# Attention and depthwise convolution on one core: projection of both quads in eight tiles, four score banks, one batch scaled by ScalarE, taps of two batch pairs in turn

## The chip, the cores and the metric

One core of a Trainium2 chip. The metric is the device time of one execution in microseconds (us), lower is better.

## What is computed

Eight images of 16x16 positions with 64 channels go through a self-attention layer and then a depthwise 3x3 convolution without its centre tap, each with its input added. Cut from the reference:

```python
f = xf @ Wf + bf                     # xf: (8, 256, 64), Wf and Wg: (64, 8)
g = xf @ Wg + bg
hh = xf @ Wh + bh
attn = softmax(einsum('bnd,bmd->bnm', g, f), axis=-1)
o = einsum('bnm,bmc->bnc', attn, hh) @ Wo + bo
x = gamma * o + xf                   # back to (8, 16, 16, 64)
...
k = kernel * mask                    # centre tap set to 0
out = conv(x, k, 'SAME', depthwise) + x
```

## The kernel before, in words

Everything is fp32 and lives on the chip from the first load to the last store. Channels lie on partitions: batch pair j (batches 2j and 2j+1) takes 128 partitions, 64 for each. Two quads of four batches share the first stage.

`project(q, w)` (lines 392 to 402) makes f (w=0) or g (w=1) of quad q: four matmuls with 64 rows and 32 columns of the array each, one per batch. A batch with an even number reads partitions 0 to 63 and one with an odd number 64 to 127; `strip(i)` gives the 32 output partitions, so that a quad uses four of the eight 64x32 tiles and the other quad the other four. Each f and g is kept four times in its strip, as high and low parts: ScalarE (ACT) writes `masked` in `mask_high` (line 215), VectorE (DVE) writes `split` in `split_low` (line 280). `make_weights` multiplies Wh by Wo, scaled by gamma in `keep_weights`; `make_values(j)` gives the values of a batch pair, copied by `keep_values` on ACT.

For batch i then: `score(i)` on TensorE (PE), two matmuls into one PSUM bank; `row_max(i)` on DVE; `exponentiate(i)` on ACT, two Exp with their row sums; `invert(i)` on DVE; `normalise(i)` on GpSimd (POOL, line 184), two scalings into `weights`; `flip(i)` on PE, four transposes; `keep_flip(i)`, a copy of 128x512 by ACT for batches 3, 5, 6 and 7, by DVE for the others. For pair j: `mix(j)` on PE, `residual(j)` on DVE, which writes the padded image `y`; then the eight outer taps. `convolve(j)` does four (pairs 0 and 1) or six (pairs 2 and 3) of them on PE with diagonal matrices, half into the bank of `mix(j)` (`straight`), half into another (`crossed`); `tap(j, n)` (line 310) does the rest on DVE, each reading and writing `acc`. `add_straight(j)` adds the first half from PSUM, `uncross(j)` on ACT copies the second with its two halves exchanged, and `add_crossed(j)` on POOL (for pair 3 `add_last_crossed` on DVE) makes the result, stored by a DMA.

There are eight PSUM banks. Scores use three in turn, so `score(i)` waits for `exponentiate(i-3)`; `mix(2)` uses the bank of `mix(0)` and waits for `add_straight(0)`; `mix(3)` that of `score(1)`. The input comes in two loads on SyncE's queue: the weights of f and g with pairs 0 and 1 (line 158), and pairs 2 and 3 (line 159). ACT's queue loads `pack_a` and `pack_b`. Seven matmuls on a constant keep PE at work until the data is there (line 489).

The order on each engine is written out by hand: one list of calls per engine, run strictly in turn, with semaphores between engines. On PE (lines 488 to 524) that list is:

```python
project(0, 0); project(0, 1); project(1, 0); make_weights(); project(1, 1)
score(0); score(1); score(2); make_values(0); make_values(1); make_values(2)
score(3); score(4); make_values(3); flip(0); flip(1); score(5); score(6)
flip(2); score(7); flip(3); mix(0); mix(1); flip(4); flip(5)
convolve(0); convolve(1); flip(6); flip(7); mix(2); mix(3); convolve(2); convolve(3)
```

Of the kernel before, what the change touches and what calls it, by code (L numbers as in the profile page):

```python
# [34 lines left out]
ALU = mybir.AluOpType  # L35
# [40 lines left out]
def attention_then_depthwise(nc, x, pack_a, pack_b, out):  # L76
    with ExitStack() as ctx:  # L77
# [5 lines left out]

        bank = [ctx.enter_context(nc.psum_tensor(f"bank{i}", [P, 512], F32)) for i in range(8)]

        score_bank = bank[0:3]
        flip_bank = bank[3:5]
        mix_bank = [bank[5], bank[6], bank[5], bank[1]]
        crossed_bank = [bank[7], bank[2], bank[0], bank[7]]
        fg_bank = [bank[4:6], bank[6:8]]  # L90
        weight_bank = bank[3]
        value_bank = bank[3:7]
# [34 lines left out]
        inv_set, weights_set, flip_psum = sem("inv_set"), sem("weights_set"), sem("flip_psum")  # L127
# [39 lines left out]
        @block.gpsimd  # L167
        def _(pool):
            nc.gpsimd.memset(ones[:], 1.0).then_inc(ones_set, 1)
            pool.wait_ge(ones_set, 1)  # L170
            nc.gpsimd.affine_select(ident[:], ones[:], pattern=[[-1, P]], compare_op=ALU.is_equal, fill=0.0,
                                    base=0, channel_multiplier=1).then_inc(ident_set, 1)
            nc.gpsimd.memset(wv[:], 0.0).then_inc(wv_zero, 1)
            nc.gpsimd.memset(y[:], 0.0).then_inc(pads_set, 1)

            pool.wait_ge(ident_set, 1)
            nc.gpsimd.tensor_tensor(eye[:], ident[:, 0:C], ident[:, C:P], ALU.add).then_inc(eye_set, 1)
            pool.wait_ge(eye_set, 1)
            pool.wait_ge(pa_in, 16)
            for n, t in enumerate(OUTER[:PE_DIAGS]):  # L180
                nc.gpsimd.tensor_scalar(tap_diag[:, n, :], eye[:], pa[:, TAP + t:TAP + t + 1], 1.0,
                                        ALU.mult, ALU.mult).then_inc(tap_set, 1)

            def normalise(i):
                pool.wait_ge(inv_set, i + 1)
                for h in range(HALF):
                    nc.gpsimd.tensor_scalar(weights[:, i, h, :], expd[:, i, h, :], inv_sum[:, i, h:h + 1], 1.0,  # L187
                                            ALU.mult, ALU.mult).then_inc(weights_set, 1)
# [12 lines left out]
            normalise(5)  # L201
            normalise(6)
            normalise(7)
            add_crossed(0)
            add_crossed(1)
            add_crossed(2)

        @block.scalar
        def _(act):
# [4 lines left out]

            def mask_high(q, w):

                act.wait_ge(fg_psum, 2 * q + w + 1)
                nc.scalar.activation(masked[:, q, w, :], fg_bank[q][w][:, 0:N], ACT.Identity,  # L218
                                     scale=pa[:, IS_LO_F + w:IS_LO_F + w + 1],
                                     bias=pa[:, BF_LO + w:BF_LO + w + 1]).then_inc(masked_set, 1)  # L220
# [14 lines left out]
            def exponentiate(i):  # L235
                act.wait_ge(max_set, i + 1)
                for h in range(HALF):
                    last = nc.scalar.activation(expd[:, i, h, :], score_bank[i % 3][:, N * h:N * h + N], ACT.Exp,  # L238
                                                bias=neg_max[:, i, h:h + 1], accum_out=row_sum[:, i, h:h + 1])
                    last.then_inc(exp_set, 1)  # L240

            def keep_flip(i):
                act.wait_ge(flip_psum, i + 1)
# [17 lines left out]
            keep_values(1)  # L261
            exponentiate(2)
            exponentiate(3)
            exponentiate(4)
            keep_values(2)
            keep_values(3)
            exponentiate(5)
            keep_flip(3)
            exponentiate(6)
            exponentiate(7)  # L270
            keep_flip(5)
            uncross(0)
            uncross(1)
            keep_flip(6)
# [4 lines left out]
        def _(dve):  # L279
# [5 lines left out]

            def row_max(i):
                dve.wait_ge(score_psum, i + 1)
                nc.vector.tensor_reduce(neg_max[:, i, :], score_bank[i % 3][:].rearrange("p (h m) -> p h m", h=HALF),  # L288
                                        AX_X, ALU.max, negate=True).then_inc(max_set, 1)

            def invert(i):
# [64 lines left out]
            invert(3)  # L356
            keep_flip(1)
            row_max(5)
            keep_flip(2)
            invert(4)  # L360
            row_max(6)
            row_max(7)
            invert(5)
            residual(0)
            tap(0, 0)
            residual(1)
            tap(0, 1)
            invert(6)
            tap(0, 2)
            invert(7)  # L370
            tap(0, 3)
            keep_flip(4)
            add_straight(0)
            tap(1, 0)
            tap(1, 1)
            tap(1, 2)
            tap(1, 3)
            add_straight(1)
            residual(2)
# [9 lines left out]

        @block.tensor  # L390
        def _(pe):
            def project(q, w):

                if w == 0:
                    pe.wait_ge(x_in[q], 16)
                col = (WF, WG)[w]
                for i in range(QUAD * q, QUAD * (q + 1)):
                    rows = slice(C * (i % PAIR), C * (i % PAIR) + C)
                    at = slice(STACK * strip(i), STACK * strip(i) + STACK)
                    last = nc.tensor.matmul(fg_bank[q][w][at, 0:N], wx[rows, col:col + STACK], xc[rows, i // PAIR, :],  # L400
                                            start=True, stop=True)
                last.then_inc(fg_psum, 1)

# [21 lines left out]

            def score(i):
                pe.wait_ge(split_set, 2 * (i // QUAD) + 2)
                if i >= 3:
                    pe.wait_ge(exp_set, 2 * (i - 2))
                rows = slice(STACK * strip(i), STACK * strip(i) + STACK)  # L430
                f, g = split[rows, i // QUAD, 0, :], split[rows, i // QUAD, 1, :]
                for h in range(HALF):
                    last = nc.tensor.matmul(score_bank[i % 3][:, N * h:N * h + N], g[:, P * h:P * h + P], f, start=True, stop=True)  # L433
                last.then_inc(score_psum, 1)

            def flip(i):
                pe.wait_ge(weights_set, 2 * (i + 1))
                if i < 2:
                    pe.wait_ge(value_set, i + 1)
                else:  # L440
# [25 lines left out]
            def convolve(j):  # L466
                pe.wait_ge(y_set, j + 1)
                if j == 0:
                    pe.wait_ge(tap_set, PE_DIAGS)
                    pe.wait_ge(split_set, 2 * QUADS)  # L470
                elif j == 1:
                    pe.wait_ge(exp_set, 2 * 6)
                elif j == 2:
# [39 lines left out]
            mix(0)  # L513
            mix(1)
# [48 lines left out]
```

## Time and profile before

| what | value |
|---|---|
| median of two runs | 31.21 us (31.1 and 31.32) |
| the profiled execution | 30.48 us |
| its span, first to last instruction | 28.7 us |
| granted TensorE clock, mean of the span | 0.979 of full speed |
| busy: PE, DVE, ACT, POOL | 22.8, 20.0, 16.9, 14.3 us |

All times in the trace count from the first instruction of the profiled execution. A span is shorter than the time of its execution, here by 1.8 us. An instruction's duration reaches from its start to the end of its last write; the next one on the same engine often starts before that, so that the step from start to start is the share of the engine that an instruction takes. The shown ends of matmuls are modelled. A float32 matmul leaves two records, one for each of its passes.

### The profile page before, as it was taken

The numbers are of one execution on the slowest core, as the hardware profiler recorded it, in microseconds if no ns is written. First come the engines' busy times: TensorE is split into PE (matmuls) and PEld (weight loads), VectorE is DVE, ScalarE is ACT, GpSimd is POOL, SyncE is SP. The second block draws the span as 40 slices with busy tenths as digits, with TensorE's granted clock in tenths as the row PEclk, the third lists the DMA queues.
The fourth block names the chain that finished last, engine by engine and source line by source line (L and its number), as shares of the span: only waits on it lengthen the run. The fifth ranks groups of instructions, "written<-read, shape, count | busy, mean of one in ns | idle before, by whom it ended". The sixth has DMA issues, their size and how long they took to land.

```text
span 28.7 us, 650 instructions
## 1 busy us (share of the span) xinstructions
PE 22.8 (79%) x223; PEld 13.8 (48%) x223; DVE 20.0 (70%) x47; ACT 16.9 (59%) x54; POOL 14.3 (50%) x34
## 2 busy tenths in 40 slices
PE   0899999949946799999999999999996999900000
PEld 0332244338923597768563767577370767200000
DVE  0000000696999997999999999999999998579000
ACT  0059506999699999999999925789900006300000
POOL 2899059800005995990668739999004500450000
PEclk9999999999999999999999999999999999999965
DMA  0059930000000000000000000000050014002350
GB/s 0 0 77 306 367 106 0 0 0 0 0 0 0 0 0 0 0 0 0 23 0 0 0 0 0 0 0 0 0 182 0 0 66 140 0 0 76 107 182 0
DMA packets 1090, 1.17 MB, mean 41 GB/s; under 512 B 256, under 2 KB 832, under 8 KB 1088
## 3 DMA queue, kind: packets, MB, share of 16 engines
q1 hardware_dynamic: 864, 1.08, 11.3%
q10 hardware_dynamic: 224, 0.06, 0.9%
q8 instruction: 2, 0.03, 0.5%
HBM read 0.62 MB, written 0.52 MB: 40 GB/s over the span
## 4 chain that ended last, share of the span: by engine, by line
DVE 46%; PE 30%; ACT 9%; issue 4%; DVEq 2%; ACTq 0%
DVE acc L317 15%; PE bank L489 11%; PE bank L483 9%; DVE neg_max L288 8%; DVE flipped L297 7%; ACT expd L238 7%; DVE acc L324 4%; DVE y L304 4%; PE bank L433 4%; DVE split L283 3%; PE bank L422 2%; PE bank L400 2%; ACT masked L218 2%; PE bank L444 2%; DVEq L77 2%
## 5 line engine op out<-in xcount | busy, mean ns | idle before, releaser
L187 POOL TENSOR_SCALAR weights<-expd,inv_sum 128x256 f32<-128x256 f32 x16 | 8.0, 516 | 5.6 <-DVE inv_sum L293 5.6
L238 ACT ACTIVATE expd<-bank,neg_max 128x256 f32<-128x256 f32 x16 | 7.4, 498 | 0.3 <-DVE neg_max L288 0.3
L283 DVE SCALAR_TENSOR_TENSOR split<-bank,pa,masked 128x256 fp32r<-128x256 f32 x4 | 1.7, 476 | 5.3 <-ACT masked L218 5.3
L288 DVE TENSOR_REDUCE neg_max<-bank 128x2 f32<-128x512 f32 x8 | 5.2, 677 | 0.3 <-PE bank L433 0.3
L483 PE MATMUL bank<-y,tap_diag 64*64 64x256 f32 x40 | 4.8, 380 | 0.3 <-DVE y L304 0.3
L484 PE MATMUL bank<-y,tap_diag 64*64 64x256 f32 x40 | 4.8, 380 | 0.0
L444 PE MATMUL bank<-ident,weights 128*128 128x128 f32 x32 | 4.7, 281 | 0.0
L317 DVE SCALAR_TENSOR_TENSOR acc<-y,pa,acc 128x256 f32<-128x256 f32 x8 | 4.3, 536 | 0.1
L193 POOL TENSOR_TENSOR result<-uncrossed,acc 128x256 f32<-128x256 f32 x3 | 2.3, 778 | 4.0 <-ACT uncrossed L249 2.1
L462 PE MATMUL bank<-flipped,values 128*64 128x256 f32 x32 | 4.1, 388 | 0.0
L444 PEld LDWEIGHTS bank<-ident,weights 128*128 128x128 f32 x32 | 3.4, 141 | 1.2 <-POOL weights L187 1.0
L433 PE MATMUL bank<-split 32*128 32x256 f32 x16 | 2.9, 322 | 1.2 <-ACT expd L238 0.8
L489 PE MATMUL bank<-const-bfloat16-1.0 128*128 128x512 bf16 x7 | 3.1, 613 | 0.8 <-PEq L555 0.8
L238 ACT ACTIVATION_READ_ACCUMULATOR expd<-bank,neg_max 128x1 f32 x16 | 3.7, 229 | 0.0
L483 PEld LDWEIGHTS bank<-y,tap_diag 64*64 64x64 f32 x40 | 2.7, 133 | 1.9 <-DVE y L304 0.8
L248 ACT COPY uncrossed<-bank 64x256 f32<-64x256 f32 x3 | 1.1, 368 | 3.6 <-PE bank L484 3.5
L433 PEld LDWEIGHTS bank<-split 32*128 32x128 f32 x16 | 1.8, 182 | 2.5 <-DVE split L283 1.4
L218 ACT ACTIVATE masked<-bank,pa 128x256 fp32r<-128x256 f32 x4 | 2.0, 560 | 1.3 <-PE bank L400 1.3
L462 PEld LDWEIGHTS bank<-flipped,values 128*64 128x64 f32 x32 | 2.1, 136 | 1.5 <-ACT flipped L244 0.4
L297 DVE COPY flipped<-bank 128x512 f32<-128x512 f32 x4 | 2.7, 681 | 0.1
L484 PEld LDWEIGHTS bank<-y,tap_diag 64*64 64x64 f32 x40 | 2.7, 133 | 0.0
L244 ACT COPY flipped<-bank 128x512 f32<-128x512 f32 x4 | 2.2, 587 | 0.6 <-PE bank L444 0.6
(30 smaller groups left out, 25.3 us busy)
## 6 DMA issues: line engine op xcount, KB each, us to landing
out<-result SPq DMA_DIRECT2D x4, 128.0 KB, 1.7
wx<-ahead_x SPq DMA_DIRECT2D x1, 288.0 KB, 2.7
wx<-ahead_x SPq DMA_DIRECT2D x1, 256.0 KB, 3.0
pb<-pack_b ACTq DMA_DIRECT2D x1, 48.2 KB, 3.2
pa<-pack_a ACTq DMA_DIRECT2D x1, 8.5 KB, 2.9
```

The lines of the kernel that those rows point to most:

```text
L187: nc.gpsimd.tensor_scalar(weights[:, i, h, :], expd[:, i, h, :], inv_sum[:, i, h:h + 1], 1.0, ALU.mult, ALU.mult).then_inc(weights_set, 1)
L218: nc.scalar.activation(masked[:, q, w, :], fg_bank[q][w][:, 0:N], ACT.Identity, scale=pa[:, IS_LO_F + w:IS_LO_F + w + 1], bias=pa[:, BF_LO ...
L238: last = nc.scalar.activation(expd[:, i, h, :], score_bank[i % 3][:, N * h:N * h + N], ACT.Exp, bias=neg_max[:, i, h:h + 1], accum_out=row ...
L288: nc.vector.tensor_reduce(neg_max[:, i, :], score_bank[i % 3][:].rearrange("p (h m) -> p h m", h=HALF), AX_X, ALU.max, negate=True).then_i ...
L297: nc.vector.tensor_copy(flipped[:, i].rearrange("p h n -> p (h n)"), flip_bank[i % 2][:]).then_inc(dve_flipped, 1)
L317: nc.vector.scalar_tensor_tensor(acc[:, j], tap_view(j, t), pa[:, TAP + t:TAP + t + 1], acc[:, j] if n else tap_view(j, CENTRE), ALU.mult, ...
L433: last = nc.tensor.matmul(score_bank[i % 3][:, N * h:N * h + N], g[:, P * h:P * h + P], f, start=True, stop=True)
L444: last = nc.tensor.transpose(flip_bank[i % 2][:, N * k + P * h:N * k + P * h + P], weights[:, i, h, P * k:P * k + P], ident[:])
L462: last = nc.tensor.matmul(mixed(j)[C * b:C * b + C], values[:, i, k, :], flipped[:, i, k, :], start=(k == 0), stop=(k == HALF - 1))
L483: nc.tensor.matmul(straight(j)[rows], tap_diag[rows, direct, :], tap_view(j, OUTER[direct])[rows], **flags)
L484: last = nc.tensor.matmul(crossed(j)[other], tap_diag[rows, cross, :], tap_view(j, OUTER[cross])[rows], **flags)
L489: nc.tensor.matmul(bank[0][:], unit[:, 0:P], unit, start=True, stop=True)
```

## The change

- `project(w)` makes f (then g) of all eight batches in one go, on all eight 64x32 tiles, and waits for both loads of x. `make_weights` comes behind both. `mask_high` waits for f or g of all batches.
- Scores use four banks: the fourth is bank 7, in which g of quad 1 lay, so `score(3)` waits for all four splits, and `score(i)` from 4 on for `exponentiate(i-4)`. `score(5)` stands right behind `score(4)`, `score(6)` and `score(7)` together ahead of `flip(2)`. The banks of `mix(3)` and of all crossed halves change with it, and `convolve(0)` waits for `exponentiate(4)`.
- `normalise(6)` moves from POOL to ACT, behind `keep_flip(5)` and ahead of `uncross(0)`. `flip(6)` waits for it there.
- ACT does `keep_values(2)` ahead of `exponentiate(4)`. DVE does `row_max(6)` and `invert(4)` ahead of `keep_flip(2)`, and the taps of pairs 0 and 1 in turn.

The diff, cut to its core:

```diff
-        score_bank = bank[0:3]
+        score_bank = [*bank[0:3], bank[7]]
         flip_bank = bank[3:5]
-        mix_bank = [bank[5], bank[6], bank[5], bank[1]]
-        crossed_bank = [bank[7], bank[2], bank[0], bank[7]]
+        mix_bank = [bank[5], bank[6], bank[5], bank[7]]
+        crossed_bank = [bank[0], bank[1], bank[2], bank[0]]
...
             normalise(5)
-            normalise(6)
             normalise(7)
...
-                act.wait_ge(fg_psum, 2 * q + w + 1)
+                act.wait_ge(fg_psum, w + 1)
...
+            def normalise(i):
+                act.wait_ge(inv_set, i + 1)
+                for h in range(HALF):
+                    nc.scalar.activation(weights[:, i, h, :], expd[:, i, h, :], ACT.Copy, scale=inv_sum[:, i, h:h + 1]).then_inc(act_weights_set, 1)
...
             exponentiate(3)
+            keep_values(2)
             exponentiate(4)
-            keep_values(2)
             keep_values(3)
...
             keep_flip(5)
+            normalise(6)
             uncross(0)
...
             row_max(5)
+            row_max(6)
+            invert(4)
             keep_flip(2)
-            invert(4)
-            row_max(6)
             row_max(7)
             invert(5)
             residual(0)
             tap(0, 0)
             residual(1)
+            invert(6)
             tap(0, 1)
-            invert(6)
+            tap(1, 0)
+            invert(7)
             tap(0, 2)
-            invert(7)
+            tap(1, 1)
+            keep_flip(4)
             tap(0, 3)
-            keep_flip(4)
+            tap(1, 2)
             add_straight(0)
-            tap(1, 0)
-            tap(1, 1)
-            tap(1, 2)
             tap(1, 3)
             add_straight(1)
...
-            def project(q, w):
+            def project(w):
 
                 if w == 0:
-                    pe.wait_ge(x_in[q], 16)
+                    for q in range(QUADS):
+                        pe.wait_ge(x_in[q], 16)
                 col = (WF, WG)[w]
-                for i in range(QUAD * q, QUAD * (q + 1)):
+                for i in (0, 5, 1, 4, 2, 7, 3, 6):
...
                 pe.wait_ge(split_set, 2 * (i // QUAD) + 2)
-                if i >= 3:
-                    pe.wait_ge(exp_set, 2 * (i - 2))
+                if i == 3:
+                    pe.wait_ge(split_set, 2 * QUADS)
+                elif i >= 4:
+                    pe.wait_ge(exp_set, 2 * (i - 3))
...
             def flip(i):
-                pe.wait_ge(weights_set, 2 * (i + 1))
+                if i == 6:
+                    pe.wait_ge(act_weights_set, 2)
+                else:
+                    pe.wait_ge(pool_weights_set, 2 * (i + 1 - (i > 6)))
...
-            project(0, 0)
-            project(0, 1)
-            project(1, 0)
+            project(0)
+            project(1)
             make_weights()
-            project(1, 1)
             score(0)
...
             score(4)
+            score(5)
             make_values(3)
             pe.wait_ge(ident_set, 1)
             flip(0)
             flip(1)
-            score(5)
             score(6)
+            score(7)
             flip(2)
-            score(7)
             flip(3)
```

Three places in the order of instructions. First TensorE's queue from the warm-up to the weights, before (L400 is the projection, `x_in0` and `x_in1` are the semaphores of the two loads):

```order
1 L489 MATMUL bank<-const-bfloat16-1.0 128x512 x7
2 L400 MATMUL bank<-wx 32x256 [waits x_in0]
3 L400 MATMUL bank<-wx 32x256 x7
4 L400 MATMUL bank<-wx 32x256 [waits x_in1]
5 L400 MATMUL bank<-wx 32x256 x3
6 L409 MATMUL bank<-pb 64x64 [waits pb_in]
```

and in the changed kernel (L407 is the projection now):

```order
1 L501 MATMUL bank<-const-bfloat16-1.0 128x512 x7
2 L407 MATMUL bank<-wx 32x256 [waits x_in1,x_in0]
3 L407 MATMUL bank<-wx 32x256 x15
4 L416 MATMUL bank<-pb 64x64 [waits pb_in]
5 L417 MATMUL bank<-pb 64x1
```

The wait for the second load has moved from the ninth projection matmul to the first, and all sixteen stand ahead of the weights.

Second, ScalarE's queue from the last Exp on (L248 and L249 of before are the two halves of `uncross`, L253 and L254 now; L244 is `keep_flip`, L249 now):

```order
 L238 ACTIVATE expd,row_sum<-bank,neg_max 128x256 x4
-L244 COPY flipped<-bank 128x512
-L248 COPY uncrossed<-bank 64x256
-L249 COPY uncrossed<-bank 64x256
-L248 COPY uncrossed<-bank 64x256
-L249 COPY uncrossed<-bank 64x256
-L244 COPY flipped<-bank 128x512 x2
...
+L249 COPY flipped<-bank 128x512
+L245 ACTIVATE weights<-expd,inv_sum 128x256 x2
...
+L249 COPY flipped<-bank 128x512 x2
```

The two scalings of batch 6 (L245) now stand ahead of `uncross(0)`, and so ahead of the two copies of batches 6 and 7 behind it.

Third, VectorE's queue from `residual(1)` on, before (L304 `residual`, L317 `tap`, L293 `invert`, L297 `keep_flip(4)`, L324 `add_straight`):

```order
21 L304 SCALAR_TENSOR_TENSOR y<-bank,bias_y,wx 128x16x16 [waits mix_psum]
22 L317 SCALAR_TENSOR_TENSOR acc<-y,pa,acc 128x256 [waits conv_step]
23 L293 RECIPROCAL inv_sum<-row_sum 128x2 [waits exp_set]
24 L317 SCALAR_TENSOR_TENSOR acc<-y,pa,acc 128x256 [waits conv_step]
25 L293 RECIPROCAL inv_sum<-row_sum 128x2 [waits exp_set]
26 L317 SCALAR_TENSOR_TENSOR acc<-y,pa,acc 128x256 [waits conv_step]
27 L297 COPY flipped<-bank 128x512 [waits flip_psum]
28 L324 TENSOR_TENSOR acc<-bank,acc 128x256 [waits conv_psum,conv_step]
29 L317 SCALAR_TENSOR_TENSOR acc<-y,pa 128x256 [waits y_set]
30 L317 SCALAR_TENSOR_TENSOR acc<-y,pa,acc 128x256 [waits conv_step] x3
31 L324 TENSOR_TENSOR acc<-bank,acc 128x256 [waits conv_psum,conv_step]
```

and in the changed kernel (L310 `residual`, L323 `tap`, L299 `invert`, L303 `keep_flip(4)`, L330 `add_straight`):

```order
21 L310 SCALAR_TENSOR_TENSOR y<-bank,bias_y,wx 128x16x16 [waits mix_psum]
22 L299 RECIPROCAL inv_sum<-row_sum 128x2 [waits exp_set]
23 L323 SCALAR_TENSOR_TENSOR acc<-y,pa,acc 128x256 [waits conv_step]
24 L323 SCALAR_TENSOR_TENSOR acc<-y,pa 128x256 [waits y_set]
25 L299 RECIPROCAL inv_sum<-row_sum 128x2 [waits exp_set]
26 L323 SCALAR_TENSOR_TENSOR acc<-y,pa,acc 128x256 [waits conv_step] x2
27 L303 COPY flipped<-bank 128x512 [waits flip_psum]
28 L323 SCALAR_TENSOR_TENSOR acc<-y,pa,acc 128x256 [waits conv_step] x2
29 L330 TENSOR_TENSOR acc<-bank,acc 128x256 [waits conv_psum,conv_step]
30 L323 SCALAR_TENSOR_TENSOR acc<-y,pa,acc 128x256 [waits conv_step]
31 L330 TENSOR_TENSOR acc<-bank,acc 128x256 [waits conv_psum,conv_step]
```

Three taps of pair 1 have moved ahead of `add_straight(0)`, where the tap behind another is always one of the other pair.

## Rows read from the trace of the kernel before

**Rows 1.** Page: busy tenths of VectorE and ScalarE in 40 equal slices.

```profile
DVE  0000000696999997999999999999999998579000
ACT  0059506999699999999999925789900006300000
```

**Rows 2.** Chain that ended last: start and length in us, work.

```profile
0.82 3.06 PE bank L489 x7
```

**Rows 3.** Timeline of PE, projection: start, length, line, operation, shapes, records, idle before.

```profile
3.82 0.64 PE L400 MATMUL bank<-wx 64*32 64x256 f32 x8
...
4.26 0.64 PE L400 MATMUL bank<-wx 64*32 64x256 f32 x16
```

**Rows 4.** Timeline of ACT: first masks, then from the last Exp on.

```profile
4.58 1.02 ACT L218 ACTIVATE masked<-bank,pa 128x256 fp32r<-128x256 f32 x2 [1.31 <-PE bank L400]
...
17.08 0.59 ACT L244 COPY flipped<-bank 128x512 f32<-128x512 f32 x1 [0.57 <-PE bank L444]
18.14 0.37 ACT L248 COPY uncrossed<-bank 64x256 f32<-64x256 f32 x1 [0.47 <-PE bank L484]
18.53 0.36 ACT L249 COPY uncrossed<-bank 64x256 f32<-64x256 f32 x1
...
19.78 1.07 ACT L244 COPY flipped<-bank 128x512 f32<-128x512 f32 x2
```

**Rows 5.** Timeline of DVE, from residual(1) to residual(2) and (3).

```profile
16.00 0.47 DVE L304 SCALAR_TENSOR_TENSOR y<-bank,bias_y,wx 128x256 f32<-128x256 f32 x1
16.39 0.47 DVE L317 SCALAR_TENSOR_TENSOR acc<-y,pa,acc 128x256 f32<-128x256 f32 x1
...
16.89 0.48 DVE L317 SCALAR_TENSOR_TENSOR acc<-y,pa,acc 128x256 f32<-128x256 f32 x1
...
17.41 0.58 DVE L317 SCALAR_TENSOR_TENSOR acc<-y,pa,acc 128x256 f32<-128x256 f32 x1
17.92 0.68 DVE L297 COPY flipped<-bank 128x512 f32<-128x512 f32 x1
18.52 0.41 DVE L324 TENSOR_TENSOR acc<-bank,acc 128x256 f32<-128x256 f32 x1
...
19.56 0.83 DVE L317 SCALAR_TENSOR_TENSOR acc<-y,pa,acc 128x256 f32<-128x256 f32 x1
...
21.80 0.87 DVE L304 SCALAR_TENSOR_TENSOR y<-bank,bias_y,wx 128x256 f32<-128x256 f32 x2
```

**Rows 6.** Timeline of PE: end of mix(1), flip(4), flip(6), mix(2), mix(3), convolve(2).

```profile
15.24 0.61 PE L462 MATMUL bank<-flipped,values 128*64 128x256 f32 x4
15.79 0.33 PE L444 MATMUL bank<-ident,weights 128*128 128x128 f32 x1
...
18.86 1.09 PE L444 MATMUL bank<-ident,weights 128*128 128x128 f32 x8
19.89 2.15 PE L462 MATMUL bank<-flipped,values 128*64 128x256 f32 x16
20.95 1.08 PE L462 MATMUL bank<-flipped,values 128*64 128x256 f32 x8
22.33 0.43 PE L483 MATMUL bank<-y,tap_diag 64*64 64x256 f32 x1 [0.30 <-DVE y L304]
```

**Rows 7.** Timeline: DMA issues of the second load and of pack_b.

```profile
1.22 0.43 SPq L159 DMA_DIRECT2D wx<-ahead_x  x1
1.23 0.52 ACTq L211 DMA_DIRECT2D pb<-pack_b  x1
```

**Rows 8.** Page, DMA issues: the same two, KB, us from issue to landing.

```profile
wx<-ahead_x SPq DMA_DIRECT2D x1, 256.0 KB, 3.0
pb<-pack_b ACTq DMA_DIRECT2D x1, 48.2 KB, 3.2
```

**Rows 9.** Timeline of POOL: a scaling beside taps, and one beside `keep_flip(4)`.

```profile
17.03 0.70 POOL L187 TENSOR_SCALAR weights<-expd,inv_sum 128x256 f32<-128x256 f32 x1 [0.69 <-DVE inv_sum L293]
...
18.32 0.47 POOL L187 TENSOR_SCALAR weights<-expd,inv_sum 128x256 f32<-128x256 f32 x1
```

More of the change, by code:

```diff
@@ L126, in attention_then_depthwise @@
         score_psum, max_set, exp_set = sem("score_psum"), sem("max_set"), sem("exp_set")
-        inv_set, weights_set, flip_psum = sem("inv_set"), sem("weights_set"), sem("flip_psum")
+        inv_set, flip_psum = sem("inv_set"), sem("flip_psum")
+        pool_weights_set, act_weights_set = sem("pool_weights_set"), sem("act_weights_set")
         act_flipped, dve_flipped = sem("act_flipped"), sem("dve_flipped")
@@ L187, in normalise @@
                     nc.gpsimd.tensor_scalar(weights[:, i, h, :], expd[:, i, h, :], inv_sum[:, i, h:h + 1], 1.0,
-                                            ALU.mult, ALU.mult).then_inc(weights_set, 1)
+                                            ALU.mult, ALU.mult).then_inc(pool_weights_set, 1)
             def add_crossed(j):
@@ L237, in exponentiate @@
                 for h in range(HALF):
-                    last = nc.scalar.activation(expd[:, i, h, :], score_bank[i % 3][:, N * h:N * h + N], ACT.Exp,
+                    last = nc.scalar.activation(expd[:, i, h, :], score_bank[i % 4][:, N * h:N * h + N], ACT.Exp,
                                                 bias=neg_max[:, i, h:h + 1], accum_out=row_sum[:, i, h:h + 1])
                     last.then_inc(exp_set, 1)
+            def normalise(i):
+                act.wait_ge(inv_set, i + 1)
+                for h in range(HALF):
+                    nc.scalar.activation(weights[:, i, h, :], expd[:, i, h, :], ACT.Copy, scale=inv_sum[:, i, h:h + 1]).then_inc(act_weights_set, 1)
             def keep_flip(i):
@@ L287, in row_max @@
                 dve.wait_ge(score_psum, i + 1)
-                nc.vector.tensor_reduce(neg_max[:, i, :], score_bank[i % 3][:].rearrange("p (h m) -> p h m", h=HALF),
+                nc.vector.tensor_reduce(neg_max[:, i, :], score_bank[i % 4][:].rearrange("p (h m) -> p h m", h=HALF),
                                         AX_X, ALU.max, negate=True).then_inc(max_set, 1)
@@ L391, in _ @@
         def _(pe):
-            def project(q, w):
+            def project(w):
                 if w == 0:
-                    pe.wait_ge(x_in[q], 16)
+                    for q in range(QUADS):
+                        pe.wait_ge(x_in[q], 16)
                 col = (WF, WG)[w]
-                for i in range(QUAD * q, QUAD * (q + 1)):
+                for i in (0, 5, 1, 4, 2, 7, 3, 6):
                     rows = slice(C * (i % PAIR), C * (i % PAIR) + C)
                     at = slice(STACK * strip(i), STACK * strip(i) + STACK)
-                    last = nc.tensor.matmul(fg_bank[q][w][at, 0:N], wx[rows, col:col + STACK], xc[rows, i // PAIR, :],
+                    last = nc.tensor.matmul(fg_bank[i // QUAD][w][at, 0:N], wx[rows, col:col + STACK], xc[rows, i // PAIR, :],
                                             start=True, stop=True)
@@ L432, in score @@
                 for h in range(HALF):
-                    last = nc.tensor.matmul(score_bank[i % 3][:, N * h:N * h + N], g[:, P * h:P * h + P], f, start=True, stop=True)
+                    last = nc.tensor.matmul(score_bank[i % 4][:, N * h:N * h + N], g[:, P * h:P * h + P], f, start=True, stop=True)
                 last.then_inc(score_psum, 1)
             def flip(i):
-                pe.wait_ge(weights_set, 2 * (i + 1))
+                if i == 6:
+                    pe.wait_ge(act_weights_set, 2)
+                else:
+                    pe.wait_ge(pool_weights_set, 2 * (i + 1 - (i > 6)))
                 if i < 2:
@@ L469, in convolve @@
                     pe.wait_ge(tap_set, PE_DIAGS)
-                    pe.wait_ge(split_set, 2 * QUADS)
+                    pe.wait_ge(exp_set, 2 * 5)
                 elif j == 1:
```

## Prediction

> **What bounds the kernel now.** I read the slices of the page first. VectorE (DVE) is busy at nine tenths or nearly so from about slice 8 to slice 33, and ScalarE (ACT) from slice 10 to slice 22 [rows 1]; no engine is idle for long in that middle stretch, so what counts is the order in which the engines pass work on. The chain of work that ended last begins with the seven warm-up matmuls of line 489, which run from 0.82 to 3.88 us [rows 2]. Then come the projection, from 3.82, and the first `mask_high` on ACT at 4.58, which had waited for it [rows 3, 4]. From there ScalarE's Exp chain and DVE's copies and reductions hand over to each other. DVE then works through taps, copies and adds, 16.00 to 22.67 [rows 5], and `convolve(2)` starts on PE at 22.33 because it waited for DVE's y [rows 6]. The convolutions of pairs 2 and 3 and the last adds follow it without a choice. So an edit pays if it brings that `convolve(2)` forward, and it costs whatever it delays in the front, since nothing between the first mask and 22.33 has a long pause.
>
> **Front: the projection waits for both loads.** Before, the first projection waits for the first load alone. The second load is issued at 1.22 [rows 7] and lands 3.0 us later [rows 8], at 4.22. The changed `project(0)` needs both, so its first matmul can start at about 4.26, which is also where the trace already has matmuls of quad 1 running [rows 3]. Before it was 3.82. How long the eight tiles take can be read in that same row: sixteen records (eight matmuls of two passes each, on all eight tiles, since f of quad 1 ran beside g of quad 0) took 0.64 us from first start to last end, as long as the eight records from 3.82 [rows 3]. Doubling the tiles at work is thus free. The first mask came 0.76 after the first matmul (4.58 less 3.82), so it moves to 5.02: +0.44. The second mask needs g, which ends at 4.26 + 0.44 + 0.64 = 5.34 (0.44 for the two passes of f ahead of it, the step from 3.82 to 4.26); ACT is free for it at 5.02 + 0.46 (two masks took 1.02 with 0.56 each) = 5.48, so g is hidden. `make_weights` now comes behind all projections, some 0.5 us later; ACT takes it only after both masks, at 5.94, so it is hidden too. Everything up to the exponentials then moves by 0.44. From zero (the load is seen as soon as the warm-up ends; not below, since that runs until then [rows 2]) to 0.65 (it lands 3.2 us after 1.22, as pack_b did [rows 7, 8], and the first matmul starts 0.05 later, at 4.47): I take 0.44, since row and sum agree on 4.26.
>
> From here I count in the old clock, that is less the 0.44.
>
> **Scores, banks, flips: nothing.** Four banks let `score(5)`, `score(6)` and `score(7)` run one place earlier, each behind the exponential that the score before it waited for. `score(3)` now also waits for the splits of quad 1, some 0.2 us later, with `row_max(2)` ahead of its `row_max` on DVE to hide it. But DVE has the same eight row maxima, copies and reciprocals between 11.1 and 15.0 as before, without pause [rows 1]; `row_max(6)` comes before `keep_flip(2)` instead of behind it, and `row_max(7)` and `residual(0)` stay. `exponentiate(5)` still waits for `row_max(5)`, which keeps its place, so moving `keep_values(2)` ahead of `exponentiate(4)` only uses another slot of a full ACT. The earlier `flip(3)` lets `mix(0)` start some 0.3 us sooner, but `residual(0)` waits for DVE. Lower end −0.1, upper end +0.3 (one flip copy of 0.59 on ACT [rows 4] half exposed); I take 0.
>
> **Taps in turn.** Before, DVE goes from `residual(1)` at 16.00 to `residual(2)` at 21.80, 5.80 us [rows 5]. A tap behind an unrelated instruction takes 0.40 of the engine (16.39 to 16.89 is one tap and one reciprocal, which I split 0.40 and 0.10). The worst one took 0.83 (at 19.56, with its own predecessor just ended and GpSimd at work), against 0.48 undisturbed [rows 5]. With j=0 and j=1 in turn, from 16.00: `invert(6)` at 16.39, taps at 16.49 and 16.89, `invert(7)` 17.29, taps 17.39 and 17.79, `keep_flip(4)` 18.19, taps 18.79 and 19.19, `add_straight(0)` 19.59. GpSimd's two scalings of batch 7 fall on the taps from 17.4. In before, the tap at 17.41 took 0.58 beside such a scaling, 0.10 more [rows 5, 9]; so add 0.10: `add_straight(0)` starts at 19.69 and ends 0.41 later, at 20.10. Before it started at 18.52 [rows 5]. `tap(1,3)` at 20.02 and `add_straight(1)` at about 20.54 follow, and DVE is ready for `residual(2)` at 20.88, 0.92 earlier than before.
>
> **That gain is not the end's.** `mix(2)` reuses the bank that `add_straight(0)` reads, so PE may start it only at about 20.14, where it was 19.89 [rows 6]. It takes 1.08 like `mix(3)` [rows 6], so `residual(2)` runs at 21.25 and y of pair 2 is there at 21.73. PE, however, has `mix(3)` ahead of `convolve(2)`.
>
> **Batch 6 on ScalarE.** `mix(3)` needs the copy `keep_flip(7)`, and that stands behind the new `normalise(6)`. ACT starts `keep_flip(5)` at 17.08 and is free 0.48 later (two such copies took 1.07, one 0.59) [rows 4]: 17.56. Two scalings of 128x256 at 0.46 each, by the masks, the nearest rows in engine and shape [rows 4], end their turn at 18.48. Before, the pause from 17.56 to `uncross(0)` at 18.14 hides 0.58 of these 0.92. Then four half copies of 0.39 (18.14 to 18.53) run without a gap: `keep_flip(6)` at 20.04 instead of 19.78, +0.26. `flip(6)` itself is not late: its weights are there by about 18.6, and PE comes to it at 18.86, behind `convolve(1)` [rows 6]. So `mix(3)` goes from 20.95 to 21.21 and ends at 22.29; `mix(2)` leaves PE for it by about 21.0. When PE turns from these matmuls to another shape, the first one starts 0.06 before the shown end (15.79 against 15.24 + 0.61) [rows 6]: `convolve(2)` at 22.23 instead of 22.33, −0.10. The scalings' price lies between 0.39 each (a half copy) and 0.59 each (the copy of 512 columns) [rows 4], which makes −0.24 to +0.16; I take −0.10.
>
> **Sum.** +0.44 in the front, 0 in the middle, −0.10 at the end: +0.34 us. Against the profiled execution's own 30.48 us (span 28.7) that is 30.82; the runs shown have a median of 31.21, 0.73 above it, and get the same shift: 31.55 us, 1.1% more. About 2% is what a measurement of this kernel can tell from no change, so I call it the same.
>
> **Rivals.**
> First, slower: contention between taps and GpSimd holds `mix(2)`. The rows show the pair disturbing each other: a scaling of 0.47 us took 0.70 while taps ran [rows 9], and the tap at 17.41 0.10 more than undisturbed. `mix(3)` can wait for its copy until 21.21, and `mix(2)` gives up PE about 0.87 after its start (its 1.08 less the last pass's 0.43 are three steps, and there are four), so from 20.34 for the end of `add_straight(0)` (0.20 later than my 20.14 start of `mix(2)`) each 0.1 us goes to the end. If the three taps from 17.79 on were each as slow as the worst row (+0.35 [rows 5]) the delay is 1.05 instead of 0.10, 0.75 beyond the slack: 31.55 + 0.75 = 32.30. Against it: GpSimd has only two scalings there, and one would lie beside `keep_flip(4)`.
> Second, the milder form of it. If one engine shut the other out fully, the scaling would start at 17.87 and end at 18.35, and the second tap would wait for it, so `add_straight(0)` would be done at 20.56, 0.46 late, 0.26 beyond the slack: 31.81, on the 2% line. The rows speak against a full stop: the scaling at 17.03 would then have ended at 17.37 + 0.47 = 17.84 and not at 17.73 [rows 5, 9]. The Trainium skill, page "SBUF — State Buffer", section "Who interferes with whom", says that a DVE instruction with both inputs in SBUF contends with a GpSimd instruction that reads SBUF, and speaks of an exclusive lock on the shared port pair in which the other blocks. By that rule this rival would hold; the trace agrees that they contend, with 0.10 us where a full stop would give more.
> Third, the front costs nothing: the second load is seen when the warm-up ends. Then only −0.10 is left: 31.11. Speaking for it, only that matmuls of quad 1 were on PE by 4.3; against it, 1.22 + 3.0.
> Fourth, the change does all that it says: the front is free and ACT's scaling is hidden, so `mix(3)` ends at 22.03 as before and `convolve(2)` starts at 21.97, −0.36: 30.85. Even that is within 2%.
> Fifth, the second load lands as late as pack_b: +0.21 on the forecast, 31.76.
>
> **How the numbers follow.** Forecast 0.55; contention in full 0.08; lock 0.13; front free 0.13; all hidden 0.06; late load 0.05. The range from 31.0 to 32.1 holds all but the first rival and the fourth. Faster by over 2% (under 30.59) takes more than the fourth rival, 0.04. Slower by over 2% (over 31.83) gets the first rival's 0.08, half of the second, and 0.06 from the forecast's own upper bounds and the fifth: 0.20. The rest, 0.76, is within 2%.
>
> **What would show it.** Right: the first projection matmul at about 4.26 and the first mask near 5.0; Exp starting some 0.44 later; DVE idle ahead of `residual(2)`, waiting for `mix(2)`; `keep_flip(7)` ending later behind the scalings; `convolve(2)` released by PE itself rather than by y. Wrong: a first mask at 4.6; DVE without pause before `residual(2)`; a `mix(3)` that waits for `mix(2)`, not for the copy; `convolve(2)` more than 0.3 us off 22.67.

## The result and the profile after

The changed kernel takes 31.55 us (median of 11 runs, 31.31 to 31.88); the kernel before, run beside it, 31.2 us (10 runs, 30.41 to 31.34). Since executions of one kernel differ by up to 0.9 us, the ratio compares only the undisturbed ones, those near the quickest of each kernel: 1.0271 [1.0203, 1.0339], slower by more than the 2% that counted as a difference. So the time came out where it was forecast, by the median, and the call "within 2%" did not.

The first profile of the changed kernel was an unusually long execution, 32.99 us; the rows below are from a second profile, 31.8 us with a span of 30.0. First the slices of DVE and ACT and the granted clock on the page, answering [rows 1]:

```profile
DVE  0000000057599999799999999999945399959100
ACT  0069300479969999999999984999990004500000
PEclk9999999999999999999999999999999999999999
```

The hole that ACT has between its table load and the masks is longer than before; DVE has a new one in slices 30 to 32, where it waits for TensorE. Second the chain that ended last (start and length in us, work), in two pieces; before, this chain began with the warm-up matmuls [rows 2]:

```profile
1.21 3.05 DMA wx<-ahead_x
4.26 0.14 issue
4.40 2.03 PE bank L407 x32
6.45 0.57 ACT masked L218
...
18.46 0.59 ACT flipped L249
19.05 0.80 ACT weights L245 x2
...
19.88 0.37 ACT uncrossed L253
...
21.44 1.08 ACT flipped L249 x2
22.52 0.09 issue
22.61 1.08 PE bank L474 x8
23.70 0.36 PE bank L495
```

The front of the chain is now the second load. The tail is ACT's queue: `keep_flip(5)`, the two scalings of batch 6, `uncross(0)` and `uncross(1)`, `keep_flip(6)` and `keep_flip(7)`, and only then `mix(3)` and `convolve(2)`. The DMA rows of the page, first for the first profile, then for the second (KB, us from issue to landing), answer [rows 8]:

```profile
wx<-ahead_x SPq DMA_DIRECT2D x1, 256.0 KB, 3.4
```

```profile
wx<-ahead_x SPq DMA_DIRECT2D x1, 256.0 KB, 3.1
```

The projection by its line, that is count, then duration in ns (least, median, most), first and last start; the kernel before, then the second profile of the changed one:

```profile
L400 PE MATMUL bank<-wx x32: 376/376/401, 3.8 to 5.4; 64*32 64x256 f32 x32
```

```profile
L407 PE MATMUL bank<-wx x32: 602/629/631, 4.4 to 5.7; 64*32 64x256 f32 x32
```

A record of the projection takes 0.63 us instead of 0.38, though the page grants the clock at 9 tenths or more in every slice. By these durations TensorE went through it at the lower of its two levels, 1.2 instead of 2.4 GHz; the granted-clock row reads full there all the same, so only the durations tell. The rows of ACT and DVE that answer [rows 4, 5], from the second profile:

```profile
5.66 0.56 ACT L218 ACTIVATE masked<-bank,pa 128x256 fp32r<-128x256 f32 x1 [2.39 <-PE bank L407]
8.85 0.47 ACT L238 ACTIVATE expd<-bank,neg_max 128x256 f32<-128x256 f32 x1 [0.25 <-DVE neg_max L294]
18.94 0.91 ACT L245 ACTIVATE weights<-expd,inv_sum 128x256 f32<-128x256 f32 x2
```

```profile
18.62 0.86 DVE L323 SCALAR_TENSOR_TENSOR acc<-y,pa,acc 128x256 f32<-128x256 f32 x2
20.79 0.42 DVE L330 TENSOR_TENSOR acc<-bank,acc 128x256 f32<-128x256 f32 x1
22.47 0.48 DVE L310 SCALAR_TENSOR_TENSOR y<-bank,bias_y,wx 128x256 f32<-128x256 f32 x1 [0.42 <-PE bank L474]
```

and TensorE's and GpSimd's, which answer [rows 6, 9]:

```profile
21.35 1.08 PE L474 MATMUL bank<-flipped,values 128*64 128x256 f32 x8
22.61 1.08 PE L474 MATMUL bank<-flipped,values 128*64 128x256 f32 x8 [0.18 <-ACT flipped L249]
23.63 0.43 PE L495 MATMUL bank<-y,tap_diag 64*64 64x256 f32 x1
```

```profile
18.80 0.95 POOL L188 TENSOR_SCALAR weights<-expd,inv_sum 128x256 f32<-128x256 f32 x1 [1.08 <-DVE inv_sum L299]
```

The time splits at two marks, the first Exp (the first `exponentiate` on ACT) and the start of `convolve(2)`. The kernel before has them at 7.46 and, by [rows 6], at 22.33, 14.87 apart:

```profile
7.46 0.47 ACT L238 ACTIVATE expd<-bank,neg_max 128x256 f32<-128x256 f32 x1 [0.28 <-DVE neg_max L288]
```

This execution has them at 8.85 and 23.63, 14.78 apart. So the front lost 1.39, the rest gained 0.09, and the sum, +1.30, is the difference of the two profiled executions (31.8 less 30.48, 1.32).

### The profile page after: what moved, and what is told of

Its sections match the earlier page's. It is cut to its first block, busy times and chain, and to the rows that moved or that the text cites. A ratio compares the mean times of both kernels' runs of the same rounds, so it can differ in the third digit from the quotient of the medians.

```text
span 31.3 us, 651 instructions
## 1 busy us (share of the span) xinstructions
PE 24.8 (79%) x223; PEld 15.5 (50%) x223; DVE 19.1 (61%) x47; ACT 18.1 (58%) x56; POOL 13.5 (43%) x32
## 4 chain that ended last, share of the span: by engine, by line
PE 46%; ACT 14%; DMA 11%; DVE 9%; POOL 6%; issue 3%; DVEq 2%; SPq 1%
DMA wx<-ahead_x 11%; PE bank L474 10%; PE bank L429 9%; PE bank L495 8%; PE bank L407 7%; POOL weights L188 6%; PE bank L456 6%; ACT flipped L249 5%; PE bank L442 5%; DVE neg_max L294 4%; ACT weights L245 3%; ACT uncrossed L253 2%; ACT uncrossed L254 2%; ACT masked L218 2%; DVE split L289 2%
## 5 line engine op out<-in xcount | busy, mean ns | idle before, releaser
L188 POOL TENSOR_SCALAR weights<-expd,inv_sum 128x256 f32<-128x256 f32 x14 | 7.2, 530 | 8.6 <-DVE inv_sum L299 8.6
L429 PE MATMUL bank<-wv,wx 128*128 128x128 f32 x16 | 4.0, 427 | 0.0
L429 PEld LDWEIGHTS bank<-wv,wx 128*128 128x128 f32 x16 | 3.5, 322 | 0.4 <-issue 0.4
L323 DVE SCALAR_TENSOR_TENSOR acc<-y,pa,acc 128x256 f32<-128x256 f32 x8 | 3.6, 472 | 0.0
L442 PE MATMUL bank<-split 32*128 32x256 f32 x16 | 2.2, 449 | 0.7 <-DVE split L289 0.7
L303 DVE COPY flipped<-bank 128x512 f32<-128x512 f32 x4 | 2.7, 679 | 0.1
L253 ACT COPY uncrossed<-bank 64x256 f32<-64x256 f32 x3 | 1.1, 369 | 2.8 <-PE bank L496 2.7
```

Source lines behind the costliest of these rows:

```text
L323: nc.vector.scalar_tensor_tensor(acc[:, j], tap_view(j, t), pa[:, TAP + t:TAP + t + 1], acc[:, j] if n else tap_view(j, CENTRE), ALU.mult, ...
L429: last = nc.tensor.matmul(value_bank[j][:, P * h:P * h + P], xc[:, j, P * h:P * h + P], wv[:].rearrange("p b c -> p (b c)"), start=True, s ...
L442: last = nc.tensor.matmul(score_bank[i % 4][:, N * h:N * h + N], g[:, P * h:P * h + P], f, start=True, stop=True)
```

## Experiments

Every profile can be split in this way. The ratio is formed as above, with its 95% interval ("none": none could be formed); "front" is the first Exp less 7.46, "rest" the stretch from it to `convolve(2)` less 14.87, and their sum lies within 0.08 of the profiled execution less 30.48. Ratio and median are of many executions, the other columns of one.

| kernel | ratio | median us | profiled us | first proj. matmul | front | rest |
|---|---|---|---|---|---|---|
| changed, first profile | 1.0271 [1.0203, 1.0339] | 31.55 | 32.99 | 4.78 | +2.07 | +0.45 |
| changed again (e1) | 1.0265 [1.0161, 1.0370] | 31.46 | 31.8 | 4.40 | +1.39 | −0.09 |
| front undone (e2) | 0.9935 [0.9782, 1.0088] | 30.99 | 30.34 | 3.76 | −0.06 | −0.08 |
| front alone (e3) | 1.0332 [1.0238, 1.0426] | 31.62 | 31.61 | 4.45 | +0.69 | +0.41 |
| wait alone (e4) | 1.025 [1.0002, 1.0497] | 31.82 | 31.23 | 4.43 | +0.73 | +0.02 |
| old front, batch 6 on GpSimd (e5) | 1.0042 [0.9945, 1.0139] | 30.87 | 30.58 | 3.90 | +0.15 | −0.13 |
| old front, taps in a row (e6) | none | 31.25 | 30.48 | 3.90 | +0.08 | −0.08 |
| nine warm-ups (e7) | 1.0198 [1.0121, 1.0275] | 31.2 | 31.36 | 4.72 | +0.96 | −0.08 |
| before again (e8) | 0.9985 [0.9832, 1.0138] | 31.29 | 31.28 | 3.90 | +0.80 | +0.01 |
| old front, `uncross(1)` late (e9) | none | 30.71 | 30.6 | 3.90 | +0.58 | −0.48 |
| same, taps in a row (e10) | 0.9891 [0.9826, 0.9957] | 30.66 | 30.94 | 3.89 | +0.83 | −0.37 |
| same, batch 6 on GpSimd (e11) | 1.0024 [0.9960, 1.0088] | 31.16 | 31.19 | 3.90 | +0.84 | −0.13 |
| before, `uncross(1)` late (e12) | 0.9970 [0.9905, 1.0036] | 30.92 | 30.7 | 3.90 | +0.18 | 0.00 |

The kernel before had medians of 31.27, 31.16 and 31.15 beside these (e1 to e4, e5 to e8, e9 to e12).

**The changed kernel again, without an edit.**

> The changed kernel once more, for a second profile. Theory A (the wait for the second load delays the whole front by its landing time and nothing else): projection records of 0.38 to 0.40 us, first projection matmul near 4.3, first mask near 5.0, span near 29.1, ratio to before 1.01. Theory B (the pause of TensorE ahead of the projection costs it its clock as well): projection records of 0.63 us and a step from one weight-and-value matmul to the next of 0.21 instead of 0.11 until well behind the scores, span over 29.6, ratio 1.02 or more.

The ratio is that of the first measurement, 1.0265. The front is the loss, and larger than the forecast's 0.44; the rest is the forecast's −0.10.

**The projection of before, all else changed.**

```diff
-            project(0)
-            project(1)
-            make_weights()
+            project(0, 0)
+            project(0, 1)
+            project(1, 0)
+            make_weights()
+            project(1, 1)
```

> The changed kernel with the projections of before (quad by quad, each quad waiting for its own load, weights ahead of the last). Theory A: first mask back at 4.6, so 0.44 us less than the changed kernel and 0.1 less than before: ratio to before 0.997. Theory B: the clock is that of before as well, and the ratio is under 1 by the same 0.1 or more, with a gain over the changed kernel of 0.7 us or more in its slow executions.

The first matmul and the first Exp are back where they were:

```profile
3.76 1.32 PE L406 MATMUL bank<-wx 64*32 64x256 f32 x24
7.40 0.47 ACT L238 ACTIVATE expd<-bank,neg_max 128x256 f32<-128x256 f32 x1 [0.18 <-DVE neg_max L294]
```

The loss is gone, and −0.08 in the rest is left, which the ratio, 0.9935 [0.9782, 1.0088], can't tell from nothing. So the four banks, batch 6 on ACT, the moved instructions and the taps together are worth under a tenth of a microsecond, and the slowness is the projection's.

**The new projection alone, in the kernel before; and its wait alone.** The first puts `project(w)`, the order `project(0)`, `project(1)`, `make_weights()` and the wait of `mask_high` into the kernel before. The second leaves four tiles and the old order:

```diff
                 if w == 0:
-                    pe.wait_ge(x_in[q], 16)
+                    for k in range(QUADS):
+                        pe.wait_ge(x_in[k], 16)
```

> The kernel before with only the new projection (both quads at once, f and then g, wait for both loads). Theory A: +0.44 us, ratio 1.014, first mask near 5.0 and everything behind it moved by the same. Theory B: projection records of 0.63 us in the profile and a ratio of 1.02 or more.

> The kernel before with its own four projections, but the first of them waits for both loads. Theory A: +0.44 us as in the new projection, ratio 1.014. Theory B: the same slow clock as with the new projection, ratio 1.02 or more. If neither, the delay comes from the eight tiles and not from the wait: ratio 1.00.

Both cost much the same in the front, +0.69 and +0.73, with the matmuls of the projection at the full rate (median 0.38; in e4 some of the first took up to 0.53), so the wait does it and the eight tiles give nothing back. The rows of the new projection alone, PE and ACT, give the size:

```profile
4.45 0.45 PE L401 MATMUL bank<-wx 64*32 64x256 f32 x8 [0.48 <-DMA wx<-ahead_x]
5.28 1.02 ACT L218 ACTIVATE masked<-bank,pa 128x256 fp32r<-128x256 f32 x2 [2.00 <-PE bank L401]
8.15 0.47 ACT L238 ACTIVATE expd<-bank,neg_max 128x256 f32<-128x256 f32 x1 [0.28 <-DVE neg_max L288]
```

The first matmul is at 4.45, not 4.26, and the first mask 0.83 behind it, not 0.76 [rows 3, 4]. With the new projection the rest also lost 0.41, which I had not expected; both ratios are above the 1.014 that my main theory gave. (The median of the wait alone, 31.82, is above its profiled 31.23; what its longer executions, up to 33.11, lost no profile shows.) The windows of that profile (stretch and its length in us; busy share and records of PE, PEld, DVE, ACT, POOL; granted clock, DMA share, GB/s) show where:

```profile
6.00:7.00 1.00, 0.11 (x3) 0.11 (x4) 0.98 (x3) 0.95 (x4) 0.00 (x0) 1.00 0.00 0
7.00:8.00 1.00, 1.00 (x9) 0.86 (x10) 0.71 (x2) 0.87 (x2) 0.00 (x0) 0.68 0.00 0
8.00:9.00 1.00, 1.00 (x7) 1.00 (x7) 1.00 (x3) 0.85 (x4) 0.00 (x0) 0.50 0.00 0
9.00:10.00 1.00, 1.00 (x6) 0.96 (x5) 1.00 (x4) 1.00 (x7) 0.34 (x1) 0.50 0.00 0
10.00:11.00 1.00, 1.00 (x7) 0.64 (x6) 0.31 (x3) 1.00 (x6) 1.00 (x3) 0.62 0.00 0
11.00:12.00 1.00, 1.00 (x10) 1.00 (x11) 1.00 (x2) 0.85 (x5) 0.51 (x2) 1.00 0.00 0
```

The early projection leaves TensorE 0.11 busy from 6 to 7 us, where it waits for the splits; then the clock falls to 0.50 for some 3 us, with the scores in it. That the one brought the other is not shown. Three of this kernel's six executions have a mean granted clock of 0.943, as this one, and took 31.52 to 31.61 us; the other three, at 0.988 to 0.998, took 31.62 to 31.85, and what they lost in its place no profile shows.

**Batch 6 on GpSimd again, and taps one pair after the other, each with the old front.**

```diff
             normalise(5)
+            normalise(6)
             normalise(7)
```

(and the same line taken from ACT); the other puts DVE's list from `residual(1)` to `add_straight(1)` back as it was.

> The projections of before, and batch 6 scaled by GpSimd again; banks, score order and taps in turn stay as in the changed kernel. Theory A (at the end convolve(2) waits for mix(3), and that for the flip copy of batch 7, which the scalings on ScalarE hold by 0.26): the copy ends 0.25 earlier than in the second run, mix(3) starts when mix(2) leaves TensorE, and the whole is 0.15 to 0.25 us faster than the second run; ratio to before near 0.99. Rival C (GpSimd's two extra scalings hold the taps or flip(6) as they did before): no gain or a loss against the second run, ratio 0.997 or more.

> The projections of before and the taps of before (pair 0, then pair 1), batch 6 on ScalarE, banks and score order as in the changed kernel. Theory A (convolve(2) is held by the flip copy of batch 7, the taps have slack): y of pair 2 some 0.8 us later than in the second run, but convolve(2) only 0.1 later or not at all; ratio to before 0.99 to 1.00. Rival D (the taps in turn carry the gain at the end): 0.4 us or more slower than the second run, ratio over 1.01.

Neither list moved `convolve(2)` by more than 0.05 against the old front with both, −0.08. The reasons differ. Taps in a row give 14.79 from first Exp to `convolve(2)`, the same as taps in turn: DVE's order carries nothing while ACT's copy of batch 7 holds `mix(3)`. With batch 6 on GpSimd that hold is gone, but the gain is 0.05 and not the 0.36 of the fourth rival. Its DVE and PE rows:

```profile
17.36 1.16 DVE L323 SCALAR_TENSOR_TENSOR acc<-y,pa,acc 128x256 f32<-128x256 f32 x2
...
19.91 0.41 DVE L330 TENSOR_TENSOR acc<-bank,acc 128x256 f32<-128x256 f32 x1
```

```profile
20.47 1.95 PE L470 MATMUL bank<-flipped,values 128*64 128x256 f32 x16
22.35 0.43 PE L491 MATMUL bank<-y,tap_diag 64*64 64x256 f32 x1
```

Two taps take 1.16 where the changed kernel has 0.86, `add_straight(0)` ends at 20.32, and `mix(2)` starts at 20.47 behind it: the first rival's mechanism, contention on the taps that holds `mix(2)`, is real where GpSimd has four scalings beside them.

**Nine warm-ups in the changed kernel.**

```diff
-            for _ in range(7):
+            for _ in range(9):
```

> The changed kernel with nine warm-up matmuls instead of seven, so that TensorE has work until the second load has landed. Theory A (only the landing of the load counts): the projection starts no earlier than 4.3, perhaps up to 0.35 later, so the same time as the changed kernel or slower, ratio 1.025 to 1.04. Theory B (the pause costs the clock): projection records of 0.38 to 0.40 in the profile and 0.2 us or more less than the changed kernel, ratio under 1.02.

The projection by its line, with the columns as above:

```profile
L407 PE MATMUL bank<-wx x32: 373/376/401, 4.7 to 5.4; 64*32 64x256 f32 x32
```

The matmuls are at the full rate. That does not show that the pause ahead of the projection costs the clock: with seven warm-ups TensorE sat idle for 0.48 and 0.47 us there in e3 and e4, and the projection ran at the full rate too, while in e1 it sat idle for 0.43 and ran at half. The load landed 3.4 after its issue here, and the front still lost 0.96. The ratio, 1.0198, is 0.0067 below that of the unedited kernel, with intervals that overlap, so a gain by the longer warm-up is not settled either.

**The kernel before, profiled again.**

> The kernel before against itself, for the spread. Both theories: ratio 1.00; its interval says how much of a difference of this kind is worth believing. If the clock rises late in some of its executions too, the profile may show it: projection records of 0.63 instead of 0.38 to 0.40.

The projection by its line:

```profile
L400 PE MATMUL bank<-wx x32: 376/628/632, 3.9 to 6.3; 64*32 64x256 f32 x32
```

Without any pause ahead of it, this execution of the old kernel has matmuls of 0.63 until about 5.6, its first Exp at 8.26 and 31.28 us: +0.80, all in the front. The lower clock at the start is thus no product of the change. Of the nine profiles with the old front, five have the projection at the full rate or nearly so and four (e8 to e11) mostly at half, which makes their fronts of +0.58 to +0.84; of the five with the wait for both loads, three (e3, e4, e7) have it at the full rate and two, those of the changed kernel, at half. That the wait makes a late clock more frequent is not shown.

**`uncross(1)` behind the copies, with the old front.** If ACT's queue holds the tail, then moving the one piece that nothing there is waiting for should free it. That left 14.4 by the rows: `mix(3)` straight behind `mix(2)`.

```diff
             uncross(0)
-            uncross(1)
             keep_flip(6)
             keep_flip(7)
+            uncross(1)
```

> The second run's kernel (projections of before, all else as changed) with uncross(1) behind the flip copies of batches 6 and 7 on ScalarE instead of ahead of them. Theory A (the flip copy of batch 7 is what holds mix(3) and so convolve(2)): the copy ends some 0.5 us earlier, mix(3) follows mix(2) without a pause, convolve(2) starts about 14.4 us after the first Exp instead of 14.8, ratio to before 0.98. Rival (something else holds convolve(2)): as the second run, 0.99 to 1.00.

It came to 14.39. The rows of ACT and PE:

```profile
19.08 0.37 ACT L253 COPY uncrossed<-bank 64x256 f32<-64x256 f32 x1
...
20.14 1.07 ACT L249 COPY flipped<-bank 128x512 f32<-128x512 f32 x2 [0.30 <-PE bank L455]
21.24 0.37 ACT L253 COPY uncrossed<-bank 64x256 f32<-64x256 f32 x1
```

```profile
20.55 1.95 PE L473 MATMUL bank<-flipped,values 128*64 128x256 f32 x16
22.43 0.43 PE L494 MATMUL bank<-y,tap_diag 64*64 64x256 f32 x1
```

ACT now waits 0.30 for the flips, and the sixteen records of `mix(2)` and `mix(3)` run as one. Its median is 30.71 against 31.15, its quickest execution 30.0 against 30.52 for the kernel before beside it; no ratio could be formed.

**What carries that gain.** The same kernel with the taps of before, the same with batch 6 on GpSimd, and the kernel before with the move of `uncross(1)` alone:

> The same with the taps of before. Theory A: the copy no longer holds convolve(2), so DVE's y of pair 2 does, which comes some 0.35 us later than with taps in turn; convolve(2) about 14.5 us after the first Exp, 0.1 later than in the ninth run, ratio 0.985. If taps in turn carry nothing even now: the same as the ninth run.

> The ninth run's kernel with batch 6 scaled by GpSimd. Theory A and rival C agree after the fifth run: GpSimd's scalings hold the taps ahead of add_straight(0) and so mix(2), convolve(2) about 14.7 after the first Exp as in the fifth run; ratio 0.995, 0.3 us behind the ninth run.

> The kernel before with that one move alone. Theory A: convolve(2) waits for y there, which DVE makes late; mix(3) ends earlier and nothing else changes; ratio 1.00, convolve(2) 14.87 us after the first Exp as before. Rival: ScalarE's order is worth the same alone, ratio 0.985.

Taps in a row give 14.50, so taps in turn carry 0.11 once the hold is gone; the ratio of this one, 0.9891 [0.9826, 0.9957], is the clearest gain of the study. With batch 6 on GpSimd nothing of the move is left (14.74, as without it). In the kernel before the move gives nothing at all, since there `convolve(2)` waits for y:

```profile
22.51 0.43 PE L483 MATMUL bank<-y,tap_diag 64*64 64x256 f32 x1 [0.50 <-DVE y L304]
```

So batch 6 on ACT and the move of `uncross(1)` are worth 0.37 only together (14.87 to 14.50 in e10, which also has the other edits but the taps), and each alone at most 0.1.

## Why the prediction was right or wrong

**The front, wrong in size.** The step that failed is the +0.44 for the projection that waits for both loads. The mechanism held: the second load ends the wait, the sixteen records of f take no longer than eight, g and the weights stay hidden, and the masks are later by what the first matmul is. At the full clock it is +0.69 (e3) and +0.73 (e4). Of the 0.69, 0.63 is the first matmul, at 4.45 instead of 3.82, so 0.19 beyond the 4.26 that I took, and 0.06 what follows up to the first Exp. I had read 4.26 as the landing (4.22) and a step of 0.04, and taken the matmuls that ran from 4.26 [rows 3] as support; that row does not tell the quads apart, and TensorE was at work ahead of it. The landing came at 4.31 in e3 (3.1 after 1.21), and an idle TensorE then took 0.14 more, as the `issue` of 0.14 at 4.26 in the chain above. The upper bound that I gave this step, 0.65, was too low as well. The fifth rival, a late load, had only 0.05, and the load did land 3.4 after its issue in the first profile of the changed kernel and in that with nine warm-ups.

**The clock, not in the sum.** I let each matmul take what it took in one execution of the kernel before, in which all were at the full rate. In both profiles of the changed kernel the projection ran at half of it, until about 6.3 us in the second and until close to 13 in the first; that is the rest of the +1.39 and, with the late landing of the first (its first matmul came at 4.78), of the +2.07. The Trainium skill, page "TensorE: Matmul & The Clock Gate", Part 1, says that the throttled state is the default, that activity releases it, and that the point of release differs from run to run. The rows agree: full rate from 3.82 in the first profile of the kernel before, half rate until 5.6 in the second. A sum from one profile held that as fixed.

**At the full clock** the parts give 0.69 − 0.09 = +0.60, that is 31.08 us from 30.48, and the quickest execution of the changed kernel seen took 31.1. That is 0.69 above the 30.41 of the quickest execution of the kernel before beside it. The ratio, 2.7% or some 0.8 us, is above both; a fall of the clock as in e3, +0.41, would more than fill the gap. It does occur by the record: the mean granted clock reads 0.916 to 0.943 in five of the changed kernel's 20 executions, and under 0.97 in none of a kernel without the new projection. But no profile of the changed kernel shows such a fall, or the full rate in the projection with seven warm-ups, so what it costs here is argued and not shown.

**The middle, right.** From the first Exp to `keep_flip(5)` it is 9.62 before and 9.61 in the second profile. (It is 10.15 in the first, where the clock was at half until close to 13.)

**Batch 6 on ACT, right.** Shifted by the first Exp's 1.39, `keep_flip(6)` should come at 19.78 + 1.39 + 0.26 = 21.43 and came at 21.44; `mix(3)` at 22.60 and came at 22.61; `convolve(2)` 0.10 earlier, and it was 0.08 to 0.09 in the four profiles that have this tail at the full clock (e1, e2, e6, e7). The scalings took 0.91 together, 0.92 forecast.

**Taps in turn: the gain right, the disturbance wrong.** `residual(2)` waited 0.42 for `mix(2)`, as forecast, and the tap order carried nothing to the end (e6). But the +0.10 for contention fell on the other engine: two taps beside a scaling took 0.86, no more than the 0.87 of the pair from 20.00, while the scaling took 0.95 where [rows 9] have 0.47 and 0.70. `add_straight(0)` was 0.29 earlier than the forecast (20.79 against 19.69 + 1.39). The rule of the Trainium skill that the prediction weighed, page "SBUF — State Buffer", section "Who interferes with whom", is borne out in that the pair contends, and the 0.95 shows a longer hold than my 0.10; but it was the scaling that was held, where the second rival had the taps. With four scalings in the way (e5) the taps did pay, 1.16 for two.

**The rivals.** The front was not free (third, fourth). The contention of the first did not occur in the changed kernel and holds `mix(2)` in e5. The fifth came closest, as a part of the front's true price. None had the clock in it.

**The call.** Adding 0.34 to a median of 31.21 gave 31.55, which is the median that was measured, and that is luck. The parts make +0.60 at the full clock, and the late clock lies in the medians of both kernels (the profiled executions of the one before took 30.48 us at the full rate and 31.28 with half until 5.6) by shares that no run separates; they happen to lie 0.35 apart. By a sign that the prediction gave of being wrong, a `convolve(2)` more than 0.3 us off 22.67, its sum failed in both profiles: 23.63 in the second, 24.85 in the first. Within 2% at 0.76 was too sure.

## What to carry to other kernels

A wait for one more load is priced from its landing plus what an idle engine needs to start (0.14 us here), not from when another instruction that needs the load was already running behind work. When TensorE reaches its full clock can differ from one execution to the next of the same kernel (0.80 us in the first Exp here), so a sum from one profile needs a second one, and the durations of like matmuls, not the granted clock, show it at the start of a trace. An engine relieved of a wait is worth only what the next queue lets through: look up what stands ahead of the releasing instruction on the other engine, and move that.

## What the runs showed of the hardware

From the landing of a load to the first matmul of a TensorE that waits for it, 0.14 us went by in all five profiles that have this wait (4.26 to 4.40 in e1). The granted clock read 1.00 from the start of the trace while fp32 matmuls of 256 columns took 0.63 us instead of 0.38 (e1, e8); over the whole span it read 0.999 in the profile of the kernel before at 31.28 us and 0.979 in that at 30.48, which ran those matmuls at the full rate. The clock also fell later, after a stretch in which TensorE was busy for 0.11 of a microsecond, to 0.50 for some 3 us (e3). A GpSimd scaling of 128x256 took 0.47 beside a copy on DVE [rows 9] and 0.95 beside two taps (e1). The quickest versions here are neither kernel: the old projection with the rest of the change and `uncross(1)` behind `keep_flip(7)`, 30.71 us with taps in turn (e9) and 30.66 with the taps of before (e10), against 31.15.
